# Transfers of the first pass respaced, and six spilled pairs computed with W as the stationary operand on four 64x64 parts of the array

## What was changed

- The 16 spilled pairs are no longer 2, 5, ..., 47 but 12, 14, 17, 19, ..., 49, and the slot of a spilled y may be taken again from six pairs later on instead of eight. The loads of the feed-forward weight are issued after every second pair and not after each of the first eight, and their maxima are taken one pair later.
- Six of the spilled pairs (17, 22, 27, 32, 37, 42) read a second copy of x, `x_half`, laid out on the host: half g of the time columns on the partitions g\*64 and up, the two samples side by side. W is the stationary operand, copied to both row groups, and four matmuls of 512 columns, each on a 64x64 part of the array, make y with its channels on the partitions.
- Such a y is spilled and comes back as it is. In the second pass it is rounded and clipped four steps ahead of its turn, and a transposing DMA issued from ScalarE's queue turns the f16 tile, from one half of a slot into the other; TensorE reads its weights there. The slot is that of an output stored earlier.
- The first product of the second pass starts after two blocks of its y are quantized, then two, then four, and not after four and four. x of the first pair is loaded in two halves, as that of the last pair was. x of the last four steps goes into slots of older outputs and waits for their stores.
- GpSimd's loops and the last part of TensorE's are written out.

```diff
-HOLD = 8
+HOLD = 6
...
-    spilled = list(range(2, 50, 3))
+    spilled = [12 + 5 * k // 2 for k in range(16)]
+    rows_first = spilled[2:14:2]
...
-    W_FREE = 40
+    W_FREE = 42
...
-        return 11 + 2 * c
+        return 12 + 2 * c
...
+    row_steps = [FIRST_BACK + spilled.index(p) for p in rows_first]
+    EARLY = 4
...
+        if n >= LAST + 4:
+            return x_slot2(n - 16)
         return SLOTS if n == N_PSUM else y_slot2(n - 1)
...
+    def turn_slot(n):
+
+        m = 38 + row_steps.index(n)
+        return x_slot2(m), m
...
+    FIRST_PIECES = [(0, 2), (2, 4), (4, TC)]
...
+        def by_rows(n):
+
+            return slots[:, turn_slot(n)[0], 0:T // 2].bitcast(I16)
+
+        def turned(n):
+
+            return slots[:, turn_slot(n)[0], T // 2:T].bitcast(F16)
...
-                if p < TC:
-                    sp.dma_start(w_raw(p), ffn_wt[p * P:(p + 1) * P, :]).then_inc(s_wload[p], 16)
+                if p % 2 == 0 and p // 2 < TC:
+                    c = p // 2
+                    sp.dma_start(w_raw(c), ffn_wt[c * P:(c + 1) * P, :]).then_inc(s_wload[c], 16)
...
+                elif n >= LAST + 4:
+                    sp.wait_ge(s_stored[n % RING], 16 * (n // RING - 1))
...
+                        if p in rows_first:
+                            k = rows_first.index(p)
+                            if k >= 2 and h == 0:
+                                pool.wait_ge(s_y, RING + rows_first[k - 2] + 1)
+                            for rows in (slice(0, C), slice(C, P)):
+                                last = pool.tensor_copy(w_pair[rows, k % 2, h * D:(h + 1) * D], w[rows])
+                        else:
+                            rows = slice(h * C, (h + 1) * C)
+                            last = pool.tensor_copy(w_sel[rows, p % SELS, h * D:(h + 1) * D], w[rows])
...
+                if p in rows_first:
+                    for g in range(2):
+                        for h in range(2):
+                            rows, cols = slice(g * C, (g + 1) * C), slice(h * D, (h + 1) * D)
+                            last = pe.matmul(y_at(p)[cols, g * BANK:(g + 1) * BANK],
+                                             w_pair[rows, rows_first.index(p) % 2, cols],
+                                             slots[rows, p % RING, h * BANK:(h + 1) * BANK], start=True, stop=True,
+                                             tile_position=(g * C, h * D))
+                    last.then_inc(s_y, 1)
+                    return
...
+            for n in range(FIRST_BACK, PAIRS - 1):
+                if n not in row_steps:
+                    product(n // RING, n % RING)
+                    continue
+                pe.wait_ge(s_fin, n + 1)
+                pe.wait_ge(s_turned[row_steps.index(n)], 16)
+                for c in range(TC):
+                    for h in range(HALVES):
+                        half_out = slice(h * BANK, (h + 1) * BANK)
+                        last = pe.matmul(ps_o[:, n % 2, half_out], turned(n)[:, c * P:(c + 1) * P],
+                                         w_qt[:, c, half_out], start=(c == 0), stop=(c == TC - 1))
+                last.then_inc(s_main, 1)
...
+                if n + EARLY in row_steps:
+                    later = n + EARLY
+                    back_wait(later)
+                    m = turn_slot(later)[1]
+                    act.wait_ge(s_stored[m % RING], 16 * (m // RING + 1))
+                    act.activation(by_rows(later), slots[:, y_slot2(later), :], ACT.Copy, scale=scal[:, 1:2]
+                                   ).then_inc(s_rowround, 1)
+                if n + EARLY - 1 in row_steps:
+                    k = row_steps.index(n + EARLY - 1)
+                    act.wait_ge(s_rowclip, k + 1)
+                    act.dma_start_transpose(turned(row_steps[k]).rearrange("p (c q) -> p c q", c=TC),
+                                            by_rows(row_steps[k]).bitcast(F16)).then_inc(s_turned[k], 16)
...
+                if n + 2 + EARLY in row_steps:
+                    later = n + 2 + EARLY
+                    dve.wait_ge(s_rowround, row_steps.index(later) + 1)
+                    dve.tensor_scalar(by_rows(later).bitcast(F16), by_rows(later), -Q_MAX, Q_MAX, ALU.max, ALU.min
+                                      ).then_inc(s_rowclip, 1)
...
+    pairs = np.asarray(x).reshape(-1, 2, x.shape[1], 2, x.shape[2] // 2)
+    x_half = pairs.transpose(0, 3, 2, 1, 4).reshape(len(pairs), 2 * x.shape[1], x.shape[2])
```

More of the change, by code:

```diff
@@ L20, with adaln_ffn_kernel @@
 TRANSIT = 5
-HOLD = 8
+HOLD = 6
 LAG = 3
-def adaln_ffn_kernel(nc: bass.Bass, x, cond, cond_w, ffn_wt, ffn_b, out):
+def adaln_ffn_kernel(nc: bass.Bass, x, x_half, cond, cond_w, ffn_wt, ffn_b, out):
     B, C, T = x.shape
@@ L36, in adaln_ffn_kernel @@
     TURNS = PAIRS // RING
-    GROUPS = PAIRS // SELS
     assert 2 * C == P and NCOND * D == T and T == 2 * BANK and O == HALVES * BANK and TC == 8 and PAIRS == 64
@@ L103, in y_slot2, with rounds_to, x_count @@
         return x_slot2(after_store(n - FIRST_BACK)) if n >= FIRST_BACK else y_slot(order[n])
+    def rounds_to(n):
+        return sum(k not in row_steps for k in range(n + 1))
+    def turn_slot(n):
+        m = 38 + row_steps.index(n)
+        return x_slot2(m), m
+    def x_count(p):
+        return p // RING + (p % RING > 0)
     LAST_PARTS = [slice(0, BANK), slice(BANK, BANK + BANK // 2), slice(BANK + BANK // 2, O)]
+    FIRST_PIECES = [(0, 2), (2, 4), (4, TC)]
     with ExitStack() as ctx:
@@ L133, in adaln_ffn_kernel @@
         cond_raw = consts[0:1, 2 * P:2 * P + B].bitcast(I32)
+        w_pair = consts[:, 5 * P:7 * P].rearrange("p (k d) -> p k d", k=2)
         diags = [consts[:, (3 + k) * P:(4 + k) * P] for k in range(2)]
@@ L174, in adaln_ffn_kernel @@
         s_xq = sem("x_q_ready")
-        s_xlast = [sem(f"last_x_loaded{h}") for h in range(2)]
+        s_xhalf = {p: [sem(f"x{p}_loaded{h}") for h in range(2)] for p in (0, PAIRS - 1)}
         s_yfirst = sem("last_y_first_half_done")
-        s_rfirst = sem("first_half_rounded")
-        s_xqfirst = sem("first_half_of_x_q_ready")
+        s_rfirst = sem("first_pieces_rounded")
+        s_xqfirst = sem("first_pieces_of_x_q_ready")
+        s_rowround = sem("rows_rounded")
+        s_rowclip = sem("rows_clipped")
+        s_turned = [sem(f"rows_turned{k}") for k in range(len(row_steps))]
         s_warm = sem("array_kept_busy")
@@ L190, in load_x @@
             def load_x(p):
-                sp.dma_start(slots[:, p % RING, :], x_rows[p * P:(p + 1) * P, :]).then_inc(s_xload[p % RING], 16)
+                if p in s_xhalf:
+                    for h in range(2):
+                        half_t = slice(h * BANK, (h + 1) * BANK)
+                        sp.dma_start(slots[:, p % RING, half_t], x_rows[p * P:(p + 1) * P, half_t]
+                                     ).then_inc(s_xhalf[p][h], 16)
+                    return
+                rows = x_half[p] if p in rows_first else x_rows[p * P:(p + 1) * P, :]
+                sp.dma_start(slots[:, p % RING, :], rows).then_inc(s_xload[p % RING], 16)
             def spill(p):
@@ L202, in _ @@
                 sp.wait_ge(s_y, RING + p + 1)
[L203 to L209, removed]
+                load_x(p + RING)
                 if p - 1 in spilled:
                     spill(p - 1)
-                if p < TC:
-                    sp.dma_start(w_raw(p), ffn_wt[p * P:(p + 1) * P, :]).then_inc(s_wload[p], 16)
+                if p % 2 == 0 and p // 2 < TC:
+                    c = p // 2
+                    sp.dma_start(w_raw(c), ffn_wt[c * P:(c + 1) * P, :]).then_inc(s_wload[c], 16)
                 if p == LAST - 1:
@@ L220, in load_again @@
                     sp.wait_ge(s_sel, PAIRS)
+                elif n >= LAST + 4:
+                    sp.wait_ge(s_stored[n % RING], 16 * (n // RING - 1))
+                elif n - 1 in row_steps:
+                    sp.wait_ge(s_rowround, row_steps.index(n - 1) + 1)
                 else:
-                    sp.wait_ge(s_round, n)
+                    sp.wait_ge(s_round, rounds_to(n - 1))
                 sp.dma_start(slots[:, x_slot2(n), :], x_rows[order[n] * P:(order[n] + 1) * P, :]
@@ L258, in _, with conditions, select @@
                                pattern=[[-1, P]], channel_multiplier=1).then_inc(s_const, 1)
[L260 to L267, removed]
-                    for h in range(2):
-                        last = pool.tensor_copy(w_sel[h * C:(h + 1) * C, q, h * D:(h + 1) * D],
-                                                w_all[h * C:(h + 1) * C, bass.ds(idx[2 * (q % 2) + h], 1), :]
-                                                .rearrange("p a d -> p (a d)"))
+            def conditions(p):
+                return nc.values_load_multi_w_load_instructions(
+                    cond_in[0:1, 2 * p:2 * p + 4], engines=[mybir.EngineType.Pool], min_val=0, max_val=NCOND - 1,
+                    skip_runtime_bounds_check_because="cond_in is clamped to the table's range")[1]
```

(86 more changed lines are left out.)

## The computation

```python
# x (128, 64, 1024) f32, cond (128,) int32 in 0..15, cond weights (16, 64, 64), ffn weight (1024, 1024), bias (1024,)
def _L0_cond_ref(x, weights, condition):
    W = weights[condition]
    return jnp.einsum('bct,bcd->bdt', x, W)

def _L0_ffn_ref(x, weight, bias):
    input_scale = jnp.maximum(jnp.max(jnp.abs(x)) / FP8_MAX, EPS)      # FP8_MAX = 448, over all of y
    x_q = jnp.round(jnp.clip(x / input_scale, -FP8_MAX, FP8_MAX))
    weight_scale = jnp.maximum(jnp.max(jnp.abs(weight)) / FP8_MAX, EPS)
    weight_q = jnp.round(jnp.clip(weight / weight_scale, -FP8_MAX, FP8_MAX))
    out_q = jnp.einsum('bsi,oi->bso', x_q, weight_q)
    out = (out_q * (input_scale * weight_scale)).astype(x.dtype) + bias
    return out

x = x + _L0_ffn_ref(_L0_cond_ref(x, L0_cond_weights, itok_B_0_15), L0_ffn_weight, L0_ffn_bias)
```

## Where the time went without the edit

| | before |
|---|---|
| median of 3 runs | 357.69 us |
| the profiled execution: time / span | 358.12 / 356.4 us |
| TensorE matmul busy | 345.3 us (97%) |
| VectorE busy | 269.5 us (76%) |
| ScalarE busy | 137.2 us (38%) |
| moved by DMA | 121.36 MB, mean 341 GB/s |
| granted TensorE clock | 0.999 |
| y products (L339) on the chain that ended last | 28% |
| feed-forward products (L359) on the same chain | 59% |

### Its profile

One profiled execution on the slowest core, in us unless ns is written; L12 is line 12 of the kernel. 1 busy time (PEld: TensorE's weight loads), 2 busy tenths in 40 slices (PEclk: granted clock), 3 DMA queues, 4 the chain that ended last, 5 costly groups with the idle time before them and its releaser, 6 DMA issues.

```text
span 356.4 us, 5599 instructions
## 1 busy us (share of the span) xinstructions
PE 345.3 (97%) x2089; PEld 221.5 (62%) x2089; DVE 269.5 (76%) x288; ACT 137.2 (38%) x127; POOL 40.7 (11%) x145
## 2 busy tenths in 40 slices
PE   7998799999999999999999999999999999999995
PEld 6997699999999954444444444444444444444443
DVE  0667699767866777877878787787878778787885
ACT  1554355555555423332323323233332323333230
POOL 3222122277322100000000000000000000000000
PEclk9999999999999999999999999999999999999999
DMA  7999999999999403999999999999999999999995
GB/s 295 413 401 416 414 418 417 414 419 415 414 417 378 143 0 102 322 372 342 365 355 394 349 386 349 380 350 368 372 368 355 363 323 310 289 318 293 318 286 220
DMA packets 33716, 121.36 MB, mean 341 GB/s; under 512 B 3745, under 2 KB 4002, under 8 KB 33698
## 3 DMA queue, kind: packets, MB, share of 16 engines
q1 hardware_dynamic: 33696, 121.13, 92.2%
q10 hardware_dynamic: 2, 0.00, 0.0%
HBM read 79.17 MB, written 41.94 MB: 340 GB/s over the span
## 4 chain that ended last, share of the span: by engine, by line
PE 89%; DMA 6%; DVE 1%; issue 1%; SPq 1%; ACT 1%; POOL 0%; DVEq 0%; POOLq 0%; ACTq 0%
PE ps_o L359 59%; PE ps_y L339 28%; DMA slots<-in_x 6%; PE ps_o L346 1%; PE ps_o L339 1%; DVE y_max L491 0%; DVE y_max L459 0%; ACT x_q L418 0%; SPq L213 0%; SPq L191 0%; DVE slots L516 0%; ACT x_q L423 0%; PE ps_o L311 0%; POOL w_sel L254 0%; DVEq L108 0%
## 5 line engine op out<-in xcount | busy, mean ns | idle before, releaser
L359 PE MATMUL ps_o<-w_qt,x_q 128*128 128x512 f16 x1016 | 219.4, 379 | 0.3 <-DVE x_q L519 0.3
L359 PEld LDWEIGHTS ps_o<-w_qt,x_q 128*128 128x128 f16 x1016 | 99.3, 98 | 120.4 <-PE ps_o L316 0.7
L418 ACT ACTIVATE x_q<-slots,scal 128x1024 int16<-128x1024 f32 x61 | 70.0, 1148 | 140.7 <-PE ps_o L359 140.7
L339 PE MATMUL ps_y<-w_sel,slots 128*128 128x128 f32 x992 | 113.6, 276 | 4.4 <-DMA slots<-in_x 3.8
L339 PEld LDWEIGHTS ps_y<-w_sel,slots 128*128 128x128 f32 x992 | 112.0, 193 | 5.9 <-DMA slots<-in_x 5.3
L516 DVE SCALAR_TENSOR_TENSOR slots<-ps_o,scal,slots 128x1024 f32<-128x1024 f32 (+1 forms) x65 | 81.9, 1263 | 43.0 <-PE ps_o L359 43.0
L459 DVE TENSOR_REDUCE y_max<-slots 128x1 f32<-128x1024 f32 x61 | 74.3, 1220 | 35.0 <-ACT slots L414 34.9
L414 ACT ACTIVATE slots<-ps_y 128x1024 f32<-128x1024 f32 x61 | 62.5, 1024 | 58.0 <-PE ps_y L339 55.9
L509 DVE TENSOR_TENSOR slots<-slots,bias 128x1024 f32<-128x1024 f32 x64 | 78.0, 1219 | 0.8 <-DMA slots<-in_x 0.8
L269 POOL COPY w_sel<-slots 64x64 f32 x128 | 30.2, 236 | 76.5 <-PE ps_y L339 68.2
L502 DVE TENSOR_SCALAR x_q<-x_q 128x1024 f16<-128x1024 int16 x63 | 26.5, 420 | 0.7 <-ACT x_q L418 0.7
(11 more groups left out here) (34 smaller groups left out, 19.8 us busy)
## 6 DMA issues: line engine op xcount, KB each, us to landing
slots<-in_x SPq DMA_DIRECT2D x124, 512.0 KB, 6.3
out<-slots SPq DMA_DIRECT2D x63, 512.0 KB, 6.6
y_dram<-slots SPq DMA_DIRECT2D x16, 512.0 KB, 10.4
slots<-y_dram SPq DMA_DIRECT2D x16, 512.0 KB, 7.5
slots<-in_ffn_wt SPq DMA_DIRECT2D x8, 512.0 KB, 13.1
slots<-in_cond_w SPq DMA_DIRECT2D x1, 512.0 KB, 3.8
slots<-in_x SPq DMA_DIRECT2D x2, 256.0 KB, 4.1
bias<-in_ffn_b SPq DMA_DIRECT2D x1, 512.0 KB, 5.5
```

The source lines that it names most:

```text
L339: last = pe.matmul(y_at(p)[:, c * P:(c + 1) * P], slots[:, p % RING, c * P:(c + 1) * P], w_sel[:, p % SELS, :], start=True, stop=True)
L359: return pe.matmul(ps_o[:, buf, half_out], x_q[:, buf, c * P:(c + 1) * P].bitcast(F16), w_qt[:, c, half_out], start=(c == 0), stop=(c == T ...
L418: act.activation(x_q[:, n % 2, :], y, ACT.Copy, scale=scal[:, 1:2]).then_inc(s_round, 1)
```

## A guess before measuring

Both passes were taken as bound by TensorE, the first only just, with transfers limiting its gain. The sum was 357.7 - 7.5 + 1 - 0.3, or 351; predicted 350.8 us, range 347.5 to 356.5.

## Measured

The edit cost 3.7% of the run time.

The changed kernel takes 371.64 us (median of 6 runs, 369.86 to 377.36) against 357.69 us before: ratio 1.037, 95% interval 1.0345 to 1.0392, so 3.7% slower. The profiled execution took 370.57 us with a span of 368.8 us, 12.4 us more than before. Ratios use undisturbed executions alone: two of these six, at 375.47 and 377.36 us, are left out (the other four have a median of 371.07 us), and so is one of 378.4 us in the first experiment.

A forecast was written before the change was run, and what follows sets the result against it.

The forecast's parts named there:

- three steps of 3.45 us each to land: Near the end of the second pass, each of six transposing transfers has about three pairs' time, 3.45 us each, to land.
- 1 to 2 us of stalls: Second pass: allowance for the six transposing transfers, which no row prices; about as likely none; 1 us entered the sum.
- The chance of 0.13 for a loss: Whole kernel: probability 0.13 that the change makes it slower by over 0.2%.
- 7.8 us were forecast: First pass and start of the second: 7.5 us from the earlier pass end, 0.3 us from the earlier first product.
- its way to slower: Second pass: six late transposing transfers each stall TensorE 2 us or more, parts run two at a time; about 366 us.
- The estimate of 0.90 us: First pass: a pair on four parts streams 512 columns instead of 1024 if all run at once; six pairs save 5.4 us.
- an end 7 to 8 us earlier: First pass: transfers before x of pair 49, then the remaining pairs, put its end near 119 to 120 us.
- the 4 us forecast for spreading weights and spills: First pass: spreading weights and spills, which stand in front of x, gives back say 4 of some 6 us lost.
- 0.3 forecast: Start of the second pass: the earlier start of the first product gives 0.3 us.
- some 6 us down to late x: First pass: y ends near 127.4 us against 121.3 at TensorE's pace, about 6 us lost to late x.

The follow-up runs named there:

- the first experiment: Changed kernel with the turned tiles still made but read by nobody, the products taking the ordinary rounded tile: 372.63 us, ratio 1.0378 to the kernel before.

## Looking back

### Why the prediction was wrong

**The main cause.** The six turning transfers of 256 KB, issued every second step late in the second pass, cost some 17 us (16.8 by the medians). With them made and read by nobody the kernel took 371.69 us (without its slowest execution), with the six pairs computed on four parts but nothing turned 354.87 us, with plain copies of the same bytes in the same places 354.73 us, and with only two of the six made 355.34 us. So it is this kind of transfer, six times in this stretch, and the cost isn't proportional: two are free, six are not.

What they do is seen at the loads beside them. Loads of x issued in that stretch took 11.8 us to land (median) in the changed kernel, 4.2 us with nothing turned (5.6 us without any pair on four parts), 5.5 us with the plain copies and 5.6 us with two of the six. Each turning transfer took 2.9 us of all 16 DMA engines, 17.3 us together, where a plain copy took 0.7 us. An estimate of what was free: the kernel that turns nothing has a DMA share of 0.89 over the 62 us in which they ran, and the kernel before the change one of 0.96 between 296 and 345 us, which leaves 2 to 7 us. That makes 10 to 15 us too much. The turning added 15.6 us to the profiled span (368.8 against 353.2 us), of which 3.0 us are one product at the lower clock. The sum fits, but it is rough: the share counts up to 1.11, six plain copies of 0.7 us raised it by 0.02 only, and the engine time of a turning transfer was 2.9, 3.2 and 4.2 us in three of the kernels.

**How it reaches the end.** In the second pass of the changed kernel TensorE waited 11.8 us for turned tiles and lost 3.0 us more when one product ran at the lower of TensorE's two clocks (1.2 and 2.4 GHz) behind such a wait (6.47 us instead of 3.45; the granted clock between 330 and 350 us is 0.74). That is nearly all of the 15.2 us by which the stretch from the first to the last feed-forward matmul grew (from 221.2 to 236.4 us). But the wait for the turned tile is only where the shortage showed. When nobody read the turned tiles, the time was the same, and the waits stood at x and at ordinary roundings. When they were started eight steps ahead and not four, TensorE never waited for one, and the kernel took 370.79 us, its chain running through 45.77 us of x loads.

**The step that failed.** The prediction gave the six transfers three steps of 3.45 us each to land, and added 1 us to its sum for them (1 to 2 us of stalls) because no row priced them. They cost 16.8 us, and took 10.9, 18.5 and 24.3 us to land (least, median, most). The mechanism was missed with the size: a transfer was thought to cost the wait of its own reader, not the DMA time and queue time that it takes from x loads and roundings. The profile before showed DMA busy for 0.90 of the last 56 us, and the prediction read that as a risk for the landing and not as a budget of a few us. The chance of 0.13 for a loss was low for six transfers without a price.

The sum missed by 20.8 us (371.64 against 350.8). The turning is 15.8 of these: 16.8 measured, 1 allowed. The other 5.0 are in the first pass and the start of the second, where 7.8 us were forecast and 2.8 came, as told below. Without the turning the kernel would have landed inside the stated range.

The prediction named as its way to slower that transfers take longer than their three steps, each stalling TensorE by 2 us or more, while the four parts run only two at a time and save nothing: 366 us in all. The direction was right and the size short by 6 us. Its mechanism was the late tile, which can't be the cause by itself: the time stayed with nobody reading the tiles, and with four more steps to land. The half about the parts was wrong, as the next point says.

**The four parts.** The estimate of 0.90 us for a pair computed on four parts, with all four at once, was nearly right: 1.02 us against 1.80 for a pair on the whole array, 4.7 us of TensorE time for six. The Trainium skill, "TensorEngine Tiling (Array Packing)", section Key Properties, says that different tiles can load weights and multiply in parallel; by that rule the trace agrees, 1.02 us being near a quarter of four such streams one after another (an estimate: four times half of 1.80 us).

Nothing of these 4.7 us reached the end: 354.87 us with the four parts (nothing turned) and 355.10 without, intervals of the ratios overlapping (0.9897 to 0.9937 and 0.9910 to 0.9950). Between 40 and 100 us TensorE was busy for 2.65 us less while DMA moved the same 417 GB/s. The prediction had bounded the first pass by its transfers, at an end 7 to 8 us earlier, and left out GpSimd. GpSimd alternates the copies of W with the rounding of the feed-forward weight in pieces of 1.13 us, and a pair on four parts needs four copies of W and not two. The weight loads waited 9.0 us for it with the four parts against 1.8 without, and from 68 to 86 us the chain that ended last stays with GpSimd. So in that stretch at least GpSimd, and not TensorE, set the pace. How far late x would have held TensorE without GpSimd's work is open: no run relieved GpSimd.

**The respacing.** Of the 4 us forecast for spreading weights and spills, 2.3 came: without any pair on four parts the maximum of the last but one pair, where the chain leaves the y products, starts at 123.45 us and not at 125.72. Starting the first feed-forward product on two blocks gave 0.2 us more (0.3 forecast), and it starts at 128.90 us and not at 131.36. That kernel took 355.10 us against 357.88. The prediction put some 6 us down to late x; in the trace before, TensorE waited for x for 3.8 us up to that point, and in this kernel for 1.3 us, with 1.5 us of waits for W by GpSimd that weren't there before. Part of the 6 us was never x. A load of x of 14.16 us is still on the chain, later in the pass (from 37 us on, before from 25 us on, 15.19 us).

**What stays open.** The turning transfers cost in two ways at once: they make other DMA late, and their issue holds ScalarE's queue, for up to 10.30 us in the changed kernel, behind which roundings stand. With the tiles unread, the chain of the one profiled execution runs through two loads of x (28.6 us) and two such issues (15.1 us), so both can set the time. Long holds came only with six transfers (with two they are 1.4 and 1.6 us); that they follow from the same crowding is likely and not shown. No run issued the transfers from another queue, so the shares of the two aren't known. Nor is it shown whether their sum or their spacing decides: the two that were free stood 20.8 us apart, the six 7 to 12 us, each issued while an earlier one was in flight, and no run spread six out or put two together. The smaller parts of the change (x slots, written-out loops) weren't run apart.

### What to carry to other kernels

Price a transfer in time of the DMA engines, not in bytes, and compare it with what the busy share leaves free in the stretch where it runs. Here 17 us of it in a stretch with some 2 to 7 us free made most loads beside it late, 6 us of it cost nothing, and starting earlier, in a stretch as full, didn't help; where between the two the cost begins wasn't measured. An engine's saved time is worth what the next bound leaves of it: here TensorE was freed for 4.7 us in a pass in which transfers ran at full share and GpSimd had work on the chain, and nothing reached the end. When the wait of a consumer is the most visible cost, take the reader away before believing it: here the time stayed the same.

### What the runs showed of the hardware

- A DMA that turns a 128x1024 f16 tile from SBUF to SBUF took 2.9 us of all 16 DMA engines in the changed kernel, 3.2 us where only two ran, and 4.2 us where the six ran four steps earlier, in packets of 248 bytes on average; a plain copy of the same bytes took 0.7 us, in packets of 1.8 KB. Beside the other traffic of these kernels that is 90, 82 and 62 GB/s for the turning and some 370 GB/s for the copy, if the engines are counted as used for that alone.
- The Trainium skill, "DMA: Bandwidth & Descriptors", section Latency and other measured facts, gives an effective 261 GB/s for a DMA transpose, measured on one kernel with a non-contiguous middle dimension; by that figure the 256 KB would take an estimated 1.0 us here. The 2.9 us measured differ, and they decide. The same page's Specifications ask for 512 bytes or more for line rate; the profile agrees in kind, with 90 GB/s in packets of 248 bytes and some 370 in packets of 1.8 KB, though no run changed the packet size alone.
- The issue of such a transfer held ScalarE's queue for 1.4 to 1.7 us where none ran before it, for 1.4 and 3.6 us as the second of six in two kernels, and for up to 10.30 us later in the six; a plain copy's issue held it for 0.47 to 0.50 us.
- Between 300 and 350 us, with turning transfers in flight, DMA moved 254 to 261 GB/s at a share of 1.09 to 1.11; with six plain copies in their place it moved 325 GB/s at 0.91 between 290 and 350 us.
- Loads of x of 512 KB beside them took 11.8 us to land (median) with six turning transfers, 5.6 with two, 5.5 with six plain copies, and 4.2 and 5.6 in the two kernels with none.
- Four f32 matmuls of 512 columns on four 64x64 parts took 1.02 us together, with 0.59 to 0.64 us for each of the two records that a matmul leaves; eight f32 matmuls of 128 columns on the whole array, the same product, took 1.80 us.
